# Crop pixels in 18 tiles of their own, crop product in 9 units with its Gram between them, staging in steps of four tiles

### Which function is being tuned?

```python
# per image: x is (128, 128, 256); gn = group norm over 32 groups of 8 channels
v = gn(x)
p = v.reshape(N, C); s = p.T @ p              # 256 x 256 channel Gram, N = 16384 pixels
x = x + gamma * (p @ softmax(s).T) + v        # layer 0
v = gn(x)                                     # layer 1
xs = v[40:88, 40:88]                          # crop of 48 x 48 = 2304 pixels, reshaped (not transposed) to (256, 2304)
cov = xs @ (I - 1/M) / M @ xs.T               # 256 x 256, M = 2304
A = cov / trace(cov); Y, Z = Newton-Schulz steps on A
y = mean over the last axis of sqrt(cov)      # 256 numbers
gate = sigmoid(w2[1,1].T @ relu(w1[1,1].T @ y + b1) + b2)
out = x + gate * v
```

### What does the change do?

The 48 x 48 crop gets tiles of its own: tiles 70 to 87 hold the 2304 crop pixels, one plane (the pixels of one remainder of the reshape to 256 rows) of 128 pixels per half. The rest of the image is loaded as two runs of rows (tiles 0 to 39, 88 to 127) and six side blocks of five tiles. The crop is loaded and stored in 8 pieces. The kept groups that DMA turns are now groups 17 to 24 of 32. The crop product becomes 9 units of 512 columns (one ACT scaling, one ACT copy, one DVE subtraction, one DVE addition each) instead of 12 of 432 or 144 columns, and the Gram of a plane is placed between the units. The channel sums on PE are grouped by two groups. Staging goes by four tiles (18 steps) instead of two (36). CHAIN is placed anew: the staging that stood in "cov" and "casm" moves to "sw", "c1", "c3", "c5", "c7". 25 pairs are early, 39 late.

```diff
+TOP, SIDES, CROPPED, BOTTOM = 0, 40, 70, 88
+EDGE = BOTTOM - CROPPED
+PLANES = EDGE // 2
+ROWS = 3
+BLOCK = 5
+SIDE_BLOCKS = [(SIDES + BLOCK * i, i // 2, i % 2) for i in range(2 * ROWS)]
...
+PIECES = [(0, 0, 5, 0, 0, 0, 9), (0, 80, 3, 1, 6, 0, 9),
+          (1, 0, 5, 2, 3, 0, 9), (1, 80, 1, 1, 33, 0, 9),
+          (1, 96, 1, 0, 45, 0, 3), (1, 96, 1, 1, 0, 3, 6), (1, 112, 1, 1, 42, 0, 6), (1, 112, 1, 2, 0, 6, 3)]
...
+RUNS = [(t, AG) for t in range(0, 32, AG)] + [(32, 8)]
+RUNS_LAST = [(BOTTOM, 8), (BOTTOM + 8, 8), (BOTTOM + 16, 8), (BOTTOM + 24, 8), (BOTTOM + 32, AG), (BOTTOM + 36, AG)]
...
+KEPT = range(17, 17 + KEEP)
+
+RING_PAIRS = list(range(56, 64))
+T_PAIRS = [0, 1, 2, 3]
+STAGED = [AG * g for g in range(2, 17)] + [100, 104, 108]
+STAGED_OF = {t // 2 + i: s for s, t in enumerate(STAGED) for i in range(2)}
 STAGES = 4
...
+EARLY_PAIRS = T_PAIRS + RING_PAIRS + [44, 45] + [46, 47] + list(range(35, 44))
+LATE_PAIRS = [48, 49] + list(range(4, 35)) + list(range(50, 56))
+DVE_EARLY = 11
+
+DVE_SUMS = (2, 5, 8, 11, 14, 15, 18, 19, 22, 23, 26, 27)
 PE_SUMS = tuple(g for g in range(GROUPS) if g not in DVE_SUMS)
+PE_BATCHES = [PE_SUMS[i:i + 2] for i in range(0, len(PE_SUMS), 2)]
...
-UNIT_ROWS = 9
-UNITS = [(r, min(UNIT_ROWS, CROP - r)) for r in range(0, CROP, UNIT_ROWS)]
-CROPMM = [(u, m) for u in range(len(UNITS)) for m in range(KB)]
+UNITS = [(m, 2 * i, 2) for i in range(PLANES // 2) for m in range(KB)] + [(None, PLANES - 1, 1)]
...
-CHAIN = [("asm", "RRRRRR", GRAM_BANKS), ("rank", "RRTT", MAX_BANKS), ("max", "TT", MAX_BANKS), ("sw", "E", TP_BANKS),
-         ("crop", "SSEEE", CROP_BANKS), ("cov", "SSSSEE", TP_BANKS), ("casm", "SSSSEE", COV_BANKS), ("norm", "SS", ROOT_BANKS)]
-CHAIN += [(f"n{i}", "SSE", ROOT_BANKS) for i in range(6)] + [(f"v{i}", "SSE", ROOT_BANKS) for i in range(4)]
-CHAIN += [("w1", "SSEE", ROOT_BANKS), ("w2", "SSEE", ROOT_BANKS), ("gate", "EE", ROOT_BANKS), ("last", "EE", ROOT_BANKS)]
+CHAIN = [("asm", "RRRRRR", GRAM_BANKS), ("rank", "RRTT", GRAM_BANKS), ("max", "TT", GRAM_BANKS), ("sw", "S", TP_BANKS),
+         ("c1", "S", TP_BANKS), ("c2", "E", TP_BANKS), ("c3", "S", TP_BANKS), ("c5", "S", TP_BANKS), ("c7", "S", TP_BANKS),
+         ("crop", "E", TP_BANKS), ("cov", "E", TP_BANKS), ("casm", "EEE", COV_BANKS), ("norm", "SE", ROOT_BANKS)]
+CHAIN += [(f"n{i}", "SE", ROOT_BANKS) for i in range(6)] + [(f"v{i}", "SE", ROOT_BANKS) for i in range(4)]
+CHAIN += [("w1", "SEE", ROOT_BANKS), ("w2", "SEE", ROOT_BANKS), ("gate", "EE", ROOT_BANKS), ("last", "EE", ROOT_BANKS)]
...
+LATE_STORES = ([(2, 96, AG)] + [(4 + 2 * i, 8 + AG * i, AG) for i in range(8)]
+               + [(18 + n, t, BLOCK) for n, (t, _, _) in zip((3, 5, 8, 10, 13, 15), SIDE_BLOCKS)]
+               + [(35, 100, AG), (37, 104, AG), (38, 108, 2), (39, 110, 2)])
+
...
-                act.wait_ge(x_in[LOAD_OF[gr]], 16)
+                for i in LOADS_OF[gr]:
+                    act.wait_ge(x_in[i], LOAD_COUNT[i])
...
-            for i, (u, m) in enumerate(CROPMM):
-                row, rows = UNITS[u]
-                n, c_0, cn = rows * CROP, row * CROP // NJ, rows * CROP // NJ
+            for i, (m, j, n) in enumerate(UNITS):
                 act.wait_ge(crop_ps, i + 1)
                 if i >= CB:
-                    act.wait_ge(gl_done, i - CB + 1)
                     act.wait_ge(gs_done, i - CB + 1)
-                nc.scalar.activation(g32[:, i % CB, 0:n].rearrange("p (h w) -> p h w", h=rows),
-                                     crop_banks[i % CB][:, 0:n].rearrange("p (w h) -> p h w", h=rows), ACT.Identity,
-                                     bias=nb1[:, m:m + 1], scale=r1col[:, m:m + 1]).then_inc(g32_done, 1)
+                if m is None:
+                    for m in range(KB):
+                        last = nc.scalar.activation(g32[:, i % CB, m * C:(m + 1) * C], crop_banks[i % CB][:, m * C:(m + 1) * C],
+                                                    ACT.Identity, bias=nb1[:, m:m + 1], scale=r1col[:, m:m + 1])
+                    last.then_inc(g32_done, 1)
+                else:
+                    nc.scalar.activation(g32[:, i % CB, :], crop_banks[i % CB][:, :], ACT.Identity, bias=nb1[:, m:m + 1],
+                                         scale=r1col[:, m:m + 1]).then_inc(g32_done, 1)
                 act.wait_ge(g32_done, i + 1)
-                copy(ghl[:, m, :, 0, c_0:c_0 + cn],
-                     g32[:, i % CB, 0:n].rearrange("p (c j) -> p j c", j=NJ)).then_inc(gh_done, 1)
+                copy(unit_parts(i, 0), g32[:, i % CB, :].rearrange("p (b c) -> p b c", b=2)).then_inc(gh_done, 1)
+                if f"c{i}" in STEPS:
+                    fill(f"c{i}")
             fill("crop")
             act.wait_ge(e["cov"], 1)
             copy(e0[:, :], G0[:, :]).then_inc(e["c0e"], 1)
...
-            dve.wait_ge(e["shw"], 1)
-            v.reduce_sum(gst1[:, 0, :], groups(ROW[:, C:2 * C]), AX.X).then_inc(e["shw_read"], 1)
-            fill("max")
+            dve.wait_ge(e["rows"], 1)
+            v.reduce_sum(gst1[:, 0, :], groups(ROW[:, C:2 * C]), AX.X)
+            for last in row_to_column(mwcol, ROW[:, 0:C]):
...
-            dve.wait_ge(e["mw"], 1)
-            for last in row_to_column(mwcol, ROW[:, 0:C]):
-                link(last)
...
+            fill("max")
+            fill("sw")
             dve.wait_ge(r_done, len(RING_PAIRS))
-            for i, (u, m) in enumerate(CROPMM):
-                row, rows = UNITS[u]
-                c_0, cn = row * CROP // NJ, rows * CROP // NJ
-                g = g32[:, i % CB, 0:rows * CROP].rearrange("p (c j) -> p c j", j=NJ)
-                dve.wait_ge(g32_done, i + 1)
-                v.reduce_sum(gsum[:, m, c_0:c_0 + cn], g, AX.X).then_inc(gs_done, 1)
+            for i in range(len(UNITS)):
+                g = g32[:, i % CB, :]
                 dve.wait_ge(gh_done, i + 1)
-                tt(ghl[:, m, :, 1, c_0:c_0 + cn], g.rearrange("p c j -> p j c"), ghl[:, m, :, 0, c_0:c_0 + cn],
-                   ALU.subtract).then_inc(gl_done, 1)
+                tt(unit_parts(i, 1), g.rearrange("p (b c) -> p b c", b=2), unit_parts(i, 0), ALU.subtract).then_inc(gl_done, 1)
+                if i:
+                    dve.wait_ge(gs_done, i)
+                    tt(gsum[:, :], gsum[:, :], g, ALU.add).then_inc(gs_done, 1)
+                else:
+                    cp(gsum[:, :], g).then_inc(gs_done, 1)
+                if f"c{i}" in STEPS:
+                    fill(f"c{i}")
             fill("crop")
...
+            def channel_sums(batch):
+
+                for gr in batch:
                     for t in range(AG):
                         last = mm(ROW[QUADRANT * t:QUADRANT * (t + 1), :], ones16[:, :], half_of(gr)[:, t, :],
                                   start=(gr == PE_SUMS[0]), stop=(gr == PE_SUMS[-1]))
-                    if gr == PE_SUMS[-1]:
-                        last.then_inc(e["psum_done"], 1)
+                return last
+
+            for gr in range(GROUPS):
+                pe.wait_ge(l_done, gr + 1)
                 for t in range(AG):
                     h = half_of(gr)[:, t, :]
                     io = dict(start=(gr == 0 and t == 0), stop=(gr == GROUPS - 1 and t == AG - 1))
                     mm(G0[:, :], h[:, 0:P], h, **io)
                     last = mm(G1[:, 0:3 * P], h[:, P:C], h[:, P:2 * C], **io)
+                for batch in PE_BATCHES:
+                    if gr == batch[0]:
+                        pe.wait_ge(l_done, batch[1] + 1)
+                        sums = channel_sums(batch)
+                        if batch is PE_BATCHES[-1]:
+                            sums.then_inc(e["psum_done"], 1)
+                        else:
+                            last = sums
                 last.then_inc(gram_read if gr + 1 < GROUPS else e["gram"], 1)
             pe.wait_ge(e["fold_d"], 1)
             pe.wait_ge(e["Sc"], 1)
             mat([ps[:, 0:C] for ps in halves], Sc, Wm)[1].then_inc(e["SW"], 1)
             pe.wait_ge(e["stat"], 1)
-            row_of(ROW[:, C:2 * C], lambda k: stat[:, 1, k, :], lambda k: Wm[:, k, :]).then_inc(e["shw"], 1)
-
...
+            def crop_gram(j):
+
+                pe.wait_ge(gl_done, min(2 * (j // 2) + 2, len(UNITS)))
+                for k in range(KB):
+                    g = ghl[:, k, j, :, :].rearrange("p a c -> p (a c)")
+                    io = dict(start=(j == 0 and k == 0), stop=(j == PLANES - 1 and k == KB - 1))
+                    mm(G0[:, :], g[:, 0:P], g, **io)
+                    last = mm(G1[:, 0:3 * P], g[:, P:C], g[:, P:2 * C], **io)
+                return last
             pe.wait_ge(e["wsp"], 1)
-            fill("sw")
             pe.wait_ge(e["Q"], 1)
             row_of(MAT[:, 0:C], lambda k: onesf[:, :], lambda k: Q[:, k, :]).then_inc(e["qrow"], 1)
-            pe.wait_ge(turned_kept, 16 * KEEP)
-            pe.wait_ge(r_copied, len(RING_PAIRS))
-            crop_product(0)
-
-            pe.wait_ge(r_copied, LAST_R + 1)
-            pe.wait_ge(lT_done, LAST_T + 1)
```

(162 more changed lines are left out.)

61 lines of the change are left out of this document (25 added, 36 removed).

### Where does the old version spend its time?

The page is one execution under the profiler, slowest core; times in us unless marked ns, Lnnn a source line. Parts: engine busy times, 40 slices in busy tenths (PEclk is TensorE's granted clock), DMA queues, the critical chain, the costliest instruction groups (busy, mean ns, idle before and its releaser), DMA issues.

```text
span 225.1 us, 3692 instructions; the slowest of 8 cores (220.5 to 225.1 us)
## 1 busy us (share of the span) xinstructions
PE 201.1 (89%) x1468; PEld 141.9 (63%) x1468; DVE 166.3 (74%) x299; ACT 102.4 (45%) x153; POOL 41.4 (18%) x48
## 2 busy tenths in 40 slices
PE   2778969999999869987999199999999999999991
PEld 2334423444445757523759078899998888888881
DVE  4579959999922988798917956666667999995451
ACT  4345536756702594699909457778652000000000
POOL 2000000000000101100000101000007999996000
PEclk9999996999999999999999769999999999999999
DMA  7999599999999940000040699999996999999995
GB/s 175 272 314 333 209 316 325 346 330 298 208 206 191 188 120 3 0 1 0 3 93 0 125 180 210 208 204 154 225 166 124 371 337 343 336 347 340 352 361 205
DMA packets 62817, 47.95 MB, mean 213 GB/s; under 512 B 55632, under 2 KB 56144, under 8 KB 61136
## 3 DMA queue, kind: packets, MB, share of 16 engines
q1 hardware_dynamic: 60928, 40.90, 72.9%
q10 hardware_dynamic: 1872, 6.82, 8.7%
HBM read 17.30 MB, written 16.78 MB: 151 GB/s over the span
## 4 chain that ended last, share of the span: by engine, by line
PE 51%; DVE 8%; ACT 5%; issue 1%; DVEq 0%
PE TP L824 15%; PE G L824 8%; PE ROW L824 6%; PE X L824 4%; PE G L841 4%; PE MAT L824 4%; ACT parts L371 2%; DVE kept L498 2%; PE COL L849 2%; PE X L841 2%; ACT kept L429 2%; PE G L957 2%; PE G L958 1%; DVE parts L660 1%; PE ROW L855 1%; DVE kept L658 1%
## 5 line engine op out<-in xcount | busy, mean ns | idle before, releaser
L895 PE MATMUL G<-parts 128*128 128x512 f16 x96 | 37.7, 393 | 1.5 <-DVE parts L550 1.5
L371 ACT ACTIVATE parts<-xs 128x1024 f16<-128x1024 f32 x24 | 24.5, 1052 | 22.4 <-DMA xs<-in_x 19.8
L550 DVE TENSOR_TENSOR parts<-xs,parts 128x1024 f16<-128x1024 f32 x24 | 28.4, 1219 | 7.8 <-ACT parts L371 7.8
L896 PE MATMUL G<-parts 128*128 128x384 f16 x96 | 32.1, 335 | 0.0
L371 ACT ACTIVATE kept<-xs 128x512 f16<-128x512 f32 (+1 forms) x44 | 28.4, 701 | 7.2 <-DMA xs<-kept 3.6
L498 DVE TENSOR_TENSOR kept<-xs,kept 128x512 f16<-128x512 f32 x36 | 23.0, 687 | 4.4 <-ACT kept L371 3.8
L365 POOL TENSOR_TENSOR xs<-xs,kept 128x512 f32<-128x512 f32 x14 | 17.8, 1271 | 29.6 <-ACT xs L371 29.6
L824 PE MATMUL TP<-wsp,xs 128*128 128x256 f16 x180 | 21.8, 272 | 0.0
L895 PEld LDWEIGHTS G<-parts 128*128 128x128 f16 x96 | 9.6, 100 | 15.6 <-issue 4.6
L824 PEld LDWEIGHTS TP<-wsp,xs 128*128 128x128 f16 x180 | 17.6, 99 | 2.6
L824 PE MATMUL G<-wf,xs 128*128 128x256 f16 x156 | 18.2, 273 | 0.0
(11 more groups left out here) (241 smaller groups left out, 342.3 us busy)
## 6 DMA issues: line engine op xcount, KB each, us to landing
xs<-in_x SPq DMA_DIRECT2D x13, 1024.0 KB, 22.6
out<-xs SPq DMA_DIRECT2D x18, 512.0 KB, 7.8
out<-xs ACTq DMA_DIRECT2D x13, 512.0 KB, 8.5
xs<-in_x SPq DMA_DIRECT2D x6, 512.0 KB, 8.7
kept<-in_L_conv_w SPq DMA_DIRECT2D x2, 256.0 KB, 3.6
out<-xs SPq DMA_DIRECT2D x2, 256.0 KB, 3.4
xs<-kept SPq DMA_TRANSPOSE x26, 5.1
b1c<-in_L_conv_b SPq DMA_DIRECT2D x1, 1.0 KB, 20.3
```

Of the source, the lines that this page charges most:

```text
L371: copy = lambda o, i: nc.scalar.activation(o, i, ACT.Copy)
L550: tt(half_of(gr)[:, :, C:2 * C], x_g, half_of(gr)[:, :, 0:C], ALU.subtract).then_inc(l_done, 1)
L895: mm(G0[:, :], h[:, 0:P], h, **io)
L896: last = mm(G1[:, 0:3 * P], h[:, P:C], h[:, P:2 * C], **io)
```

### What were the times without the change?

| | kernel before |
|---|---|
| timed runs, us | 226.24, 227.3, 244.1 (median 227.3) |
| span of the profiled execution, slowest core | 225.1 |
| spans of the 8 cores | 220.5 to 225.1 |
| PE, DVE, ACT, POOL busy in that span | 201.1, 166.3, 102.4, 41.4 |
| moved by DMA | 47.95 MB, of that 17.30 read from HBM and 16.78 written to it |
| chain that ended last: PE, DVE, ACT | 51%, 8%, 5% of the span |

### What was predicted before the run?

It took PE to bound the first 75 us, a serial chain to 170.6 us, then PE again. Gains of 3 + 3 + 2 - 1.3, about 7 us, from near 226.5 gave 219.5 us, with 8 chances in 10 for 214.5 to 224.5.

### Faster or slower?

New time over old: 1.034, so slower.

The changed kernel takes 234.43 us (median of 4 runs, 233.84 to 234.94), the kernel before 227.28 us in the same comparison (226.24 to 244.1); the ratio is 1.034, 95% interval 1.029 to 1.040. The forecast was 219.5 us, a gain.

The account below looks back on a forecast made before the run.

Parts of the forecast that it names:

- the chain: Serial stage between the crop product and the Newton-Schulz steps, up to 170.6 us: claimed to win 3 + 3 + 2 us.
- The load phase I leave within 1 us: First stage, taken as bound by PE to 75 us: its loads were claimed to change its time by at most 1 us.
- The last stage was given 1.3 us: PE-bound stage from 170.6 us to the end: one more pair claimed to cost 1.31 us.
- The way to the other side: Stores and crop loads in pieces on few partitions hold up both ends by 4 us each: 228 us; within 2% had 0.19.
- 3 us up to the centring: Crop units and Gram: Gram of eight of nine planes hidden under the units, sum row exposed; net 3 us earlier.
- 3 us behind it: Behind the centring: eight staging subtractions (4.81 us) gone, five early products give back about 1.5 us; some 3 us won.
- 2 us by the clock: First Newton-Schulz product: 3.76 us at half clock after PE idled; with PE kept busy, 2 us return.
- the 1.4 assumed: Crop units: DVE was claimed to need 9 times about 1.4 us.

### Why was the prediction wrong: the chain gave 8 us, the transfers took it back twice?

**Main cause.** The layout that gives the crop tiles of its own turns 6.3 MB of loads and as much of stores from plain rows (one run for each of 128 partitions, at one distance from partition to partition) into 6 side blocks (16 groups of 8 runs of 5120 bytes, "16 x 8" below) and 8 crop pieces (16 to 80 partitions each). The same DMA engines, fully busy, move 246 and 222 GB/s in these loads; with plain rows in their place they moved 324 and 335. With only the loads put back to plain rows the kernel took 222.37 us instead of 234.43, with only the stores 227.79, with both 217.25, 3.8% below the kernel before (226.6 beside those runs, 227.28 beside the changed kernel). So the transfers cost 17 us, against a gain of 9 to 10 us from all the rest.

**"The load phase I leave within 1 us": wrong, and the step that failed.** The load phase ends with the first statistics, the first reduction on the finished channel Gram. They came at 82.1 us instead of 72.9 (median of the cores). The prediction took the stage for bound by PE and gave no reason why reshaped loads should cost nothing. The page before showed ACT idle until loads arrived, and in its row of DMA busy tenths 12 of the 13 slices from 6 to 79 us are a 9 (one is a 5); so PE had little in hand. With a load rate lower by a quarter ACT waited 34.5 us for x (26.9 + 7.6) instead of 23.4 (19.8 + 3.6), and PE with it:

```profile
L371 ACT ACTIVATE parts<-xs 128x1024 f16<-128x1024 f32 x24 | 24.5, 1052 | 22.4 <-DMA xs<-in_x 19.8
L371 ACT ACTIVATE kept<-xs 128x1024 f16<-128x1024 f32 x8 | 8.0, 1050 | 3.6 <-DMA xs<-in_x 3.6
```

```profile
L429 ACT ACTIVATE parts<-xs 128x1024 f16<-128x1024 f32 x24 | 25.0, 1054 | 30.0 <-DMA xs<-in_x 26.9
L429 ACT ACTIVATE kept<-xs 128x1024 f16<-128x1024 f32 x26 | 26.8, 1048 | 8.2 <-DMA xs<-in_x 7.6
```

These windows of the kernel before and of the changed one, each on its slowest core (us, then busy PE, PEld, DVE, ACT, POOL, granted clock, DMA share, GB/s) show it:

```profile
40.00:48.00 8.00, 8.00 (x47) 3.76 (x46) 8.00 (x8) 5.63 (x6) 0.00 (x0) 1.00 1.01 346
200.00:210.00 10.00, 10.00 (x94) 8.96 (x93) 6.24 (x11) 0.00 (x0) 6.00 (x5) 1.00 1.03 345
210.00:220.00 10.00, 10.00 (x94) 8.96 (x92) 5.48 (x8) 0.00 (x0) 0.00 (x0) 1.00 1.00 360
```

```profile
40.00:48.00 8.00, 6.03 (x32) 2.75 (x29) 4.72 (x5) 1.49 (x3) 0.00 (x0) 1.00 1.02 222
200.00:210.00 10.00, 10.00 (x94) 8.98 (x92) 5.64 (x9) 0.00 (x0) 5.38 (x5) 1.00 1.03 309
210.00:220.00 10.00, 10.00 (x94) 8.96 (x93) 5.05 (x9) 0.00 (x0) 0.00 (x0) 1.00 0.97 311
```

At 40 to 48 us PE was fully busy before and is busy for 6.03 of 8 us now, with as large a DMA share. Side blocks and pieces each have about half of the loss: against plain loads of the same sizes a core's 768 packets of 5120 bytes took 78 ns more each and its 224 of 9216 bytes 229 ns more, which on 16 engines makes an estimate of 3.7 + 3.2 us, of the 8.3 us by which those plain loads brought the first statistics forward.

**The last stage was given 1.3 us for one more pair of tiles: right, and a term was missing.** The last stage begins with the first product that has the gate folded in (the first late product). From there to DVE's last addition it grew from 50.5 to 51.8 us. But DMA had moved 345 to 360 GB/s there at a share of 1.0, so a store that takes longer per byte leaves a queue behind when PE stops: 309 GB/s now, and the time from the last addition to the end went from 3.8 to 7.9 us (median of the cores), on the slowest core to 11.0. With plain stores alone it was 3.6 us. Over all stores of the changed kernel a packet of 5120 bytes took 253 ns and one of 9216 bytes 568, that is 324 and 260 GB/s on 16 engines; the plain stores of 4096 bytes that took their place, together with the other stores of that size, took 181 ns (in the kernel with loads and stores plain), 362 GB/s.

**The way to the other side was named and sized too small.** As its strongest rival the prediction had the stores and the crop's loads in pieces on few partitions hold up both ends by 4 us each, for 228 us. In the medians of the cores the start lost 9.2 us and the end 4.1; on the slowest cores, which set the time, 7.7 us (83.00 against 75.26) and 7.0. The end was sized right but for the slowest core. The start was not: the six side loads, on all 128 partitions, were not named as slow, and they were.

**The chain: right in sum, partly by luck, since its terms missed in both directions.** It was to win 3 us up to the centring (the step that takes the mean out of the crop's Gram), 3 us behind it, and 2 us by the clock; from the first statistics to the first late product it went from 95.3 to 86.9 us (medians of the cores). On the profiled cores, from the bias of the crop's scaling, the last small step ahead of the crop units, to the centring it took 30.1 us before (92.03 to 122.12) and 23.8 now (101.25 to 125.01), 6.3 won instead of 3: a unit cost DVE 1.2 us instead of the 1.4 assumed, and the transposes of the crop's Gram no longer wait behind two early products (layer-0 products of a pair of tiles that fill PE's gaps). Behind the centring 1.3 us were won instead of 3 (122.12 to 128.81 before, 125.01 to 130.43 now): the eight staging subtractions no longer stand there, but ACT copies three early products before it scales the first operand. The first Newton-Schulz product took 1.97 us instead of 3.76, as forecast: PE had been busy for 5.8 of the 10.5 us before it in the kernel before, and the granted clock (TensorE's clock as a share of its full 2.4 GHz) was 0.50 in it:

```profile
118.30:128.80 10.50, 5.76 (x54) 5.01 (x52) 9.19 (x25) 7.65 (x17) 0.93 (x1) 0.89 0.29 54
128.80:132.60 3.80, 3.79 (x10) 2.81 (x11) 1.49 (x3) 2.00 (x5) 0.00 (x0) 0.50 1.12 210
```

The timeline of the changed kernel shows ACT taking its copy first, after the centring at 125.01:

```profile
125.01 0.88 DVE L749 SCALAR_TENSOR_TENSOR Sc<-kept,scol,Sc 128x256 f32<-128x256 f32 x2
...
128.74 0.60 ACT L429 ACTIVATE xs<-TP 128x512 f32<-128x512 f32 x1 [0.71 <-PE TP L893]
129.23 0.50 ACT L508 ACTIVATE accp<-Sc,itr 128x256 f32<-128x256 f32 x1
```

About 1.5 us went the other way: on this core the steps ahead of the crop ran partly at the lower of the two clock levels (granted clock 0.83 from 90 to 100 us), and the bias came 18.3 us after the first statistics instead of 16.8. It goes with the clock from core to core of the same execution: on cores 3, 5 and 7, which were granted 1.00 in that window, it came after 16.6 us, on the five with 0.83 after 18.1 to 18.3. Cores 0 and 3:

```profile
90.00:100.00 10.00, 8.66 (x36) 6.65 (x37) 5.70 (x20) 4.83 (x9) 1.15 (x1) 0.83 0.16 45
```

```profile
90.00:100.00 10.00, 9.75 (x51) 6.74 (x52) 7.20 (x26) 5.01 (x9) 1.85 (x2) 1.00 0.15 35
```

**What in the transfers is slow.** Not the size of the run: plain loads with the same 5120 and 9216 bytes took 222.80 us, 258 instead of 336 ns for a packet of 5120 bytes and 448 instead of 677 ns for one of 9216. Hardly that runs lie end to end: with the side runs 40 KB apart but still in 16 groups of 8, a packet took 317 ns; with each side load one block of 640 KB end to end in plain form, 261 ns. Not the places that the pieces read: from plain places, on the same 16 to 80 partitions, 9216 bytes still took 675 ns. And the crop read on all 128 partitions as 16 groups of 8 still took 401 ns for 6144 bytes, where 313 would be the rate of the plain 5120-byte packets. Nor is it only the slow packet itself: plain packets of 8192 bytes took 557 ns while crop pieces moved beside them and 321 ns in the 4 us behind. What the slow ones share is the form: a source of 16 x 8 runs, or a share of the partitions, against one run for each of 128 partitions at one distance. Which engine serves which partition in either form is not in the trace, so why the form matters is open, and it was not tried with exactly equal addresses. The same split between form and size was not made for the stores.

The Trainium skill, DMA: Bandwidth & Descriptors, section "Why a DMA increments its semaphore by 16 and not by 1", says that a transfer is spread over the largest number of engines up to 16 that divides the slowest dimension on both sides. Here that is 16 for plain rows, for 16 x 8 runs and for pieces on 16, 48 or 80 partitions; the DMA share of 1.02 in the slow windows agrees, and so by that rule the loss is not one of idle engines. The same page, section "Latency and other measured facts", reports slower copies where the distance between partitions' rows is a large power of two. The runs here do not follow from a distance alone: groups 384 KB apart, which is no such power, were fast in plain form (8 partitions times 48 KB) and slow as 16 x 8.

### What carries over to other kernels?

A layout that saves work in the middle is paid for at each transfer that it reshapes: before giving a region tiles of its own, measure one of its transfers at full DMA share against a plain one, as GB/s at equal share. Where a stage has DMA at a share of 1.0, PE being fully busy is no sign that transfers have time to spare: here their loss came out nearly in full at both ends. Keep the form "one run for each of 128 partitions" for as many bytes as possible: with the sides in that form (though of other pixels) and the crop in three loads on all partitions the kernel took 226.5 us where the kernel before took 230.8 in a single run beside it, although its stores were still in the reshaped form.

### What did the runs show of the hardware that was not expected?

- The time of a packet depends on the form of its transfer, with equal size and a fully busy DMA: 5120 bytes 258 to 261 ns in plain form, 317 to 336 ns as 16 x 8 runs; 9216 bytes 448 ns on all 128 partitions, 675 to 709 ns on 16 to 80 of them.
- Plain packets beside a slow transfer were slow too: plain 8192-byte packets took 557 ns while the crop pieces moved, 321 ns right behind them, and 398 and 393 ns at the same places with all loads plain (5 and 9 tiles).
- Loads were slower at the start of the kernel: 4096-byte packets took 261 to 275 ns in the first 10 us and 200 to 217 ns later. Stores of that size took 175 to 187 ns.
- Plain loads from 10 us on, with all loads plain (5 and 9 tiles): 4096 bytes 201 ns, 5120 bytes 258, 8192 bytes 379, 9216 bytes 448, that is 326, 318, 346 and 329 GB/s on 16 engines. The size of the run made little difference there.
